# Edge attention: the accumulated sums are scaled on GpSimd, and the merges on VectorE stand one turn later

### What is the reference?

```python
aw_q_edge = q_att[etype, col_idx]
msg_edge = v_msg[etype, row_idx]
score = jnp.sum(aw_q_edge * k[row_idx], axis=-1) * (relation_pri[etype] / SQRT_DK)
m = jax.ops.segment_max(score, col_idx, num_segments=n)
ex = jnp.exp(score - m[col_idx])
denom = jax.ops.segment_sum(ex, col_idx, num_segments=n)
alpha = ex / denom[col_idx]
agg = jax.ops.segment_sum(alpha[..., None] * msg_edge, col_idx, num_segments=n)
```

### What does the change do?

The scaling of the running sums, with its waits, moves from VectorE's instruction stream to GpSimd's. There the scaling of item n - 12 stands between the buffer wait and the four gathers of item n. On VectorE the merge of an item stands in turn n + 4 instead of n + 3, and the loop has one turn more.

```diff
@@ block.gpsimd
-            for n in range(NI):
+
+            def free(n):
                 if n >= SK:
                     pool.wait_ge(vwa_ready, n - SK + 1)
                     pool.wait_ge(vwd_ready, n - SK + 1)
+
+            def gather(n):
                 for g in range(G):
                     pool.indirect_dma_start(kv[:, n % SK, g, :], None, table[:, :],
                                             bass.IndirectOffsetOnAxis(ap=K["recs"][:, n, g, ridx:ridx + 1], axis=0)).then_inc(kv_ready[n % SK], 16)
+
+            def rescale(n):
+                m, j = n // BI, n % BI
+                pool.wait_ge(fac_ready, m + 1)
+                if n:
+                    pool.wait_ge(item_done, n)
+                else:
+                    pool.wait_ge(consts, 1)
+                pool.tensor_tensor(part[:, :, :], acc[:, (n - 1) % BI, :, :], fac[:, m % 2, :, j].unsqueeze(2).to_broadcast([P, H, HV]), ALU.mult).then_inc(part_done, 1)
+
+            for n in range(NI + SK + 2):
+                if n < NI:
+                    free(n)
+                if n >= SK + 2:
+                    rescale(n - SK - 2)
+                if n < NI:
+                    gather(n)
@@ block.vector
-            def rescale(n):
-                m, j = n // BI, n % BI
-                dve.wait_ge(fac_ready, m + 1)
-                if n:
-                    dve.wait_ge(item_done, n)
-                dve.tensor_tensor(part[:, :, :], acc[:, (n - 1) % BI, :, :], fac[:, m % 2, :, j].unsqueeze(2).to_broadcast([P, H, HV]), ALU.mult).then_inc(part_done, 1)
-
@@
-            for t in range(-BI, NI + BI):
+            for t in range(-BI, NI + BI + 1):
                 m, j = divmod(t, BI)
-                n, r, x = t + BI, t - 3, t - 1
+                n, r, x = t + BI, t - 4, t - 1
@@
-                if 0 <= r < NI:
-                    rescale(r)
```

### Where does the old version spend its time?

One profiled execution on the slowest core, in us unless ns is written; L12 is line 12 of the kernel. 1 busy time (PEld: TensorE's weight loads), 2 busy tenths in 40 slices (PEclk: granted clock), 3 DMA queues, 4 the chain that ended last, 5 costly groups with the idle time before them and its releaser, 6 DMA issues. The chain is left out here.

```text
span 7303.9 us, 97165 instructions
## 1 busy us (share of the span) xinstructions
PE 4433.9 (61%) x25691; PEld 3268.1 (45%) x25691; DVE 3632.4 (50%) x7669; ACT 2259.7 (31%) x7764; POOL 3114.7 (43%) x3162
## 2 busy tenths in 40 slices
PE   1599577777766035655555505784265777777664
PEld 1366456556545024444333305674123555555542
DVE  8221488888843432222212211111424999998975
ACT  0132366666642110000002201221012555555550
POOL 0330477777720157777750020001003666666640
PEclk9999788888888567677765557997566888888885
DMA  3333688888831233333350026772114777777762
GB/s 119 87 125 120 204 255 255 260 252 259 258 94 55 68 92 104 104 105 104 104 96 27 26 44 214 263 240 76 55 60 156 223 222 226 223 228 222 227 152 77
DMA packets 603761, 1110.04 MB, mean 152 GB/s; under 512 B 157032, under 2 KB 416238, under 8 KB 599843
## 3 DMA queue, kind: packets, MB, share of 16 engines
q0 software_dynamic: 204144, 617.42, 29.2%
q1 hardware_dynamic: 399216, 488.05, 20.9%
HBM read 983.67 MB, written 208.59 MB: 163 GB/s over the span
## 5 line engine op out<-in xcount | busy, mean ns | idle before, releaser
L714 POOL DMA_INDIRECT l3e_kv<-t_table,k_recs x912 | 988.1, 1083 | 484.5 <-issue 244.1
L1370 PE MATMUL l2e_pA<-l2e_row,l2e_oh 128*128 128x257 f32 x1824 | 689.5, 543 | 741.2 <-issue 475.8
L714 POOL DMA_INDIRECT l0e_kv<-t_table,k_recs x912 | 969.5, 1063 | 292.3 <-issue 258.7
L1324 POOL DMA_INDIRECT l2e_row<-t_table,l2e_idx x912 | 878.8, 964 | 278.4 <-issue 277.5
L1370 PEld LDWEIGHTS l2e_pA<-l2e_row,l2e_oh 128*128 128x128 f32 x1824 | 470.5, 270 | 959.8 <-issue 868.8
L991 ACT ACTIVATE l0e_vw<-l0e_kv,l0e_w 128x64 f32<-128x64 f32 x2736 | 679.8, 334 | 0.0
L991 ACT ACTIVATE l3e_vw<-l3e_kv,l3e_w 128x64 f32<-128x64 f32 x2736 | 679.7, 334 | 0.1
L900 PE MATMUL l3e_pQE<-l3e_qb,l3e_ohT 128*128 128x256 bf16 x2736 | 412.6, 311 | 391.4 <-issue 361.9
L1349 DVE SCALAR_TENSOR_TENSOR l2e_acc<-l2e_acc,k_itf,l2e_pA 128x257 f32<-128x257 f32 x228 | 110.0, 482 | 926.5 <-issue 868.5
L948 PE MATMUL l0e_pA<-l0e_vw,l0e_ohf 128*128 128x260 f32 x1824 | 543.9, 450 | 11.1 <-ACT l0e_vw L991 7.7
L900 PEld LDWEIGHTS l3e_pQE<-l3e_qb,l3e_ohT 128*128 128x128 bf16 x2736 | 291.7, 110 | 487.2 <-issue 412.4
(11 more groups left out here) (452 smaller groups left out, 7573.7 us busy)
## 6 DMA issues: line engine op xcount, KB each, us to landing
exp_w<-in_L_gnn_w SPq DMA_DIRECT2D x224, 512.0 KB
t_table<-l0n_tab SPq DMA_DIRECT2D x26, 2048.0 KB, 6.9
l0e_qb<-t_q SPq DMA_DIRECT2D x228, 192.0 KB
l3e_qb<-t_q SPq DMA_DIRECT2D x228, 192.0 KB
t_agg<-l0e_acc SPq DMA_DIRECT2D x228, 130.0 KB
t_agg<-l3e_acc SPq DMA_DIRECT2D x228, 130.0 KB
l0e_drow<-t_drow SPq DMA_DIRECT2D x57, 512.0 KB
l3e_drow<-t_drow SPq DMA_DIRECT2D x57, 512.0 KB
```

The lines of the kernel that those rows point to most:

```text
L714: pool.indirect_dma_start(kv[:, n % SK, g, :], None, table[:, :], bass.IndirectOffsetOnAxis(ap=K["recs"][:, n, g, ridx:ridx + 1], axis=0)) ...
L1324: pool.indirect_dma_start(row[:, s, g, 0:D], None, table[:, :], bass.IndirectOffsetOnAxis(ap=idx[:, i, g:g + 1], axis=0)).then_inc(row_rea ...
L1370: last = pe.matmul(pA[s % 2][:, 0:W], oh[:, s, g, :], row[:, s, g, :], start=(g == 0), stop=(g == G - 1))
```

### How fast was the old version?

| what | value |
|---|---|
| median of 3 runs | 7316.92 us (7313.82 to 7321.04) |
| profiled execution | 7305.91 us, span 7303.9 us |
| busy: PE, PEld, DVE, ACT, POOL | 4433.9, 3268.1, 3632.4, 2259.7, 3114.7 us |
| first to last gather of l0e | 795.4 to 2055.3 us |
| first to last gather of l3e | 5577.4 to 7048.2 us |

### What was predicted before the run?

The prediction took GpSimd to set the pace in l0e and VectorE in l3e. From 7317 us, 148 us more in l0e and 35 us less in l3e gave 7430 us, range 7365 to 7520.

### Did it help?

Slower: a run takes 1.4% more time than it did.

| | before | changed |
|---|---|---|
| median | 7310.01 us (7289.86 to 7321.04, 6 runs) | 7410.33 us (7396.31 to 7416.27, 6 runs) |
| ratio | | 1.0138, 95% interval 1.0119 to 1.0157 |
| span of the profiled execution | 7303.9 us | 7397.8 us |
| l0e, first gather to start of last merge | 1305.4 us | 1374.1 us (+68.7) |
| l3e, first gather to start of last merge | 1516.3 us | 1552.5 us (+36.2) |

The kernel is 1.4% slower. Both edge stages grew. The rest of the program moved by some 10 us between the two profiled executions (7303.9 to 7397.8 is 93.9, the stages give 104.9), and over all nine profiled kernels of this document it took between 4471 and 4499 us, though none of them changes it.

The account below looks back on a forecast made before the run.

Parts of the forecast that it names:

- 148 us more in stage l0e: Stage l0e, where GpSimd sets the pace: 228 scalings of 0.65 us each lengthen the stage by 148 us.
- 35 us less in l3e: Stage l3e, where VectorE sets the pace: 95.8 us of scaling freed, less some 60 us of merge waits.
- The price of one scaling: GpSimd's time for one scaling of 260 elements a partition: 0.5 to 0.9 us, likeliest 0.65.
- the mechanism that was forecast: In l3e GpSimd's scaling stands behind ScalarE's weighing and delays the merge, perhaps 1 us a block, some 60 us.
- The later merge: The merge one turn later costs about one turn at each edge stage's end, a few us, within the range.

### Why was the prediction right, and where two of its terms were wrong?

The forecast was 7430 us, slower by 113 us, from 148 us more in stage l0e and 35 us less in l3e. The kernel took 7410.33 us, 1.4% more than before. That the sum came out near is luck: two terms missed in opposite directions, as l0e grew by 69 us, and l3e, forecast to shrink, grew by 36 us.

**Main cause: GpSimd sets the pace in l0e, and the scaling lengthens its stream.** l0e and l3e are the two edge stages; of the 100 us that the kernel lost, 69 lie in l0e. Before, the gathers of l0e were busy for 969.5 us of the 1260 us from first to last, 258.7 us were issue gaps (idle time in which GpSimd waited for nothing), and only 34 us were waits for a free buffer. Whatever is put on it there lengthens the stage. This is shown where nothing depends on the added work: a GpSimd multiplication of the same size whose result nobody reads, added to the kernel before, lengthened l0e by 147 us. And VectorE's side is worth nothing there: with the scaling left out on both engines l0e was 1303.6 us against 1305.4.

**The price of one scaling was right, what it adds was not.** Forecast 0.65 us, measured 0.637 us. The Trainium skill, "GPSIMD Engine Reference", section 3.1, gives 4497 ns for an addition of 2048 elements a partition on GpSimd; scaled by elements to 260 that is an estimate of 0.57 us, and the trace has 0.64.

But 228 of them, 145 us, lengthened the gathers' stretch by only 73 us (1259.9 to 1333.1). The failed step was to add them to gathers that stay as they are. The 216 scalings ahead of the last gather took 137 us, and GpSimd's waits before them 5 us. Three things made the sum smaller:

- The other twelve scalings stand behind the last gather, 8 us.
- The gap ahead of the first gather of an item is 0.16 us after a multiplication, and 0.30 us after a gather. In all the idle time before the gathers fell by 30 us.
- The gathers themselves got 38.5 us shorter. A gather that starts while VectorE runs a long enough operation with both inputs in SBUF is held. Before, between 1000 and 2000 us, 46 gathers of l0e started inside VectorE's one-hot operation, the comparison of 2.28 us that builds a block's one-hot matrices; their median was 2.31 us, and they ended 0.82 us after it. In the changed kernel it was 43, with a median of 1.90 us. GpSimd and VectorE now meet at every merge, so a gather falls on the one-hot operation at a fixed and later point of it. Over the whole stage, what the gathers started there took beyond 0.95 us fell from 80 to 54 us, which is 26 of the 38.5. The rest lies in shorter operations of VectorE, among them its scaling, which had held gathers for 5.6 us. That the scaling is gone from VectorE does not explain the gain by itself: with it left out on both engines the gathers still took 967.3 us.

The hold is seen in one pair of lines each, of before and of the changed kernel:

```profile
1517.74 2.28 DVE L737 TENSOR_TENSOR l0e_oh<-k_iotab,k_dlb 128x2048 bf16<-128x2048 bf16 x1
...
1518.78 2.05 POOL L714 DMA_INDIRECT l0e_kv<-t_table,k_recs  x1 [0.30 <-issue]
```

```profile
1515.95 2.28 DVE L757 TENSOR_TENSOR l0e_oh<-k_iotab,k_dlb 128x2048 bf16<-128x2048 bf16 x1
```

```profile
1517.15 1.90 POOL L717 DMA_INDIRECT l0e_kv<-t_table,k_recs  x1 [0.30 <-issue]
```

1517.74 + 2.28 + 0.82 is 1520.84, and the gather ends at 1520.83; 1515.95 + 2.28 + 0.82 is 1519.05, and so it is. The unheld gather takes 0.95 us. By the Trainium skill, "SBUF — State Buffer", section "Who interferes with whom", a VectorE instruction with two SBUF inputs contends with a GpSimd instruction that reads SBUF, and one with at most one SBUF input does not, outside the two-port performance modes. The traces agree for the first and for the operations with one input in PSUM: 165 gathers that started inside the product with `pQE` (the queries of the edges, in PSUM) kept their 0.95 us. A comparison of one bf16 tensor in SBUF with a value per partition, 0.75 us long, held gathers too: 26 of the 29 that started inside it in those 1000 us took longer than 0.99 us and ended 0.82 us after it.

**In l3e the gain was forecast from VectorE's busy time, and that was the wrong step.** VectorE was busy for 90% of the stage, and I counted all of the 95.8 us of scaling as gain. With the scaling left out on both engines l3e was only 5 us shorter, and the whole kernel only 0.23%. Once a block of four items SyncE's queue stands still until VectorE's comparison has read the single buffer of index rows; the query load, TensorE's query products and the key add follow from there, some 9.5 us that VectorE's own work does not shorten, and the stores are held by it as well. So VectorE waited for `pD`, TensorE's product that the key add needs, 152.2 us in the changed kernel instead of 77.6. With the row loads issued three items later, l3e fell by 124 us in the kernel before and by 173 us in the changed one, and the changed kernel's l3e was then the shorter, by 12 us. The sign was in the profile before: of VectorE's 54 waits for `pD` in 57 blocks, 50 stand before the key add of a block's first item:

```profile
L756 DVE TENSOR_TENSOR l3e_kv<-l3e_kv,l3e_pD 128x1024 f32<-128x1024 f32 x228 | 275.7, 1209 | 77.6 <-PE l3e_pD L907 77.6
```

**The cost in l3e has the mechanism that was forecast, and is smaller.** I had said that the scaling stands behind the buffer wait for ScalarE's weighing and that the merge waits for it, perhaps 60 us. With the scaling put ahead of that wait the merge's waits for GpSimd fell from 33.4 to 1.5 us and l3e by 42 us, to 1510.8 us, which is what it is without any scaling (1511.7). A gain of 5 and a cost of 42 us make the 36 us that l3e grew. The whole kernel fell by 26 us with that edit, to 1.0103 times the kernel before, so of the loss of 1.38% about 0.35% lies in that place; with l0e's 69 us it makes up nearly the whole loss of 100 us.

**The later merge costs nothing that can be measured**, and a few us were forecast: with scaling and merge both on VectorE, one turn later, the ratio was 0.999 (0.9977 to 1.0003).

Not settled: an unread multiplication on GpSimd costs l3e 20 us, although GpSimd has buffer waits of 240 us there; in part VectorE waits longer for `pD` (86 for 78 us) and TensorE's other results, but what carries it was not isolated.

### What carries over to other kernels?

Before work is moved to an engine, add it to that engine's stream in every stage where the code runs, gaps of issue included: here one stage had 240 us of room and the other 34. A busy share of 90% does not make an engine's time worth its face value; a wait that comes once a block belongs to a chain through other engines, and what is freed inside that chain only makes the wait longer. In an in-order queue an instruction that waits holds all behind it: put it where its wait is already over, and put moved work ahead of waits that it does not need.

### What did the runs show that I had not expected?

- Issuing SyncE's row loads three items later in the kernel before gave 1.7% (7179.01 us), more than the whole effect of the change.
- A gather that starts inside VectorE's 2.28 us one-hot operation takes 2.31 us (median of 46) instead of 0.95, one that started before it and ran into it 0.95 us. A multiplication on GpSimd is held too: in l0e the unread one had a median of 0.64 us, a mean of 0.94 and a longest of 2.77.
- A multiplication of 260 elements a partition takes 0.64 us on GpSimd and 0.42 us on VectorE, a factor of 1.5.
